# Eight heads' folded queries packed into six chunks of 128 rows, with a reordered start

**Profile.** One profiled execution on the slowest core, in us unless ns is written; L12 is line 12 of the kernel. 1 busy time (PEld: TensorE's weight loads), 2 busy tenths in 40 slices (PEclk: granted clock), 3 DMA queues, 4 the chain that ended last, 5 costly groups with the idle time before them and its releaser, 6 DMA issues.

```text
span 233.4 us, 8789 instructions; the slowest of 8 cores (231.6 to 233.4 us)
## 1 busy us (share of the span) xinstructions
PE 221.2 (95%) x3824; PEld 203.3 (87%) x3824; DVE 176.4 (76%) x362; ACT 154.7 (66%) x277; POOL 86.9 (37%) x94
## 2 busy tenths in 40 slices
PE   7789999999999989999999999999999999999980
PEld 7678899998998979999899999888989998988870
DVE  2758988878786988957977946794985577778974
ACT  2538888788687657687767878499169437646370
POOL 2017867466265440632405310442225032021342
PEclk9999999999999999999999999999999999999997
DMA  6666435024015000000000000000000000000001
GB/s 147 138 220 175 124 93 94 4 77 154 3 25 162 3 3 0 3 3 4 4 3 3 3 3 0 3 3 3 3 0 4 0 3 4 0 3 22 6 22 46
DMA packets 5768, 9.16 MB, mean 39 GB/s; under 512 B 1473, under 2 KB 3521, under 8 KB 5730
## 3 DMA queue, kind: packets, MB, share of 16 engines
q1 hardware_dynamic: 5730, 8.60, 14.1%
HBM read 8.07 MB, written 0.52 MB: 37 GB/s over the span
## 4 chain that ended last, share of the span: by engine, by line
PE 86%; DVE 6%; DMA 2%; issue 2%; ACT 2%; SPq 0%; DVEq 0%; ACTq 0%
PE ps_ring L257 15%; PE ps_ring L259 13%; PE ps_ring L258 13%; PE ps_ring L645 7%; PE ps_o L676 7%; PE ps_ring L715 7%; PE ps_s L619 6%; PE ps_s L634 4%; PE ps_ring L577 3%; PE ps_ring L718 3%; PE ps_o L696 3%; DMA raw_a<-in_wqk 2%; PE ps_ring L552 2%; PE ps_ring L533 2%; PE ps_ring L540 2%
## 5 line engine op out<-in xcount | busy, mean ns | idle before, releaser
L1241 POOL TENSOR_TENSOR prob<-prob,ssum 128x1024 f32<-128x1024 f32 (+1 forms) x24 | 39.3, 1640 | 91.4 <-DVE ssum L1123 91.4
L830 ACT ACTIVATE qk<-ps_ring 128x512 f32<-128x512 f32 (+1 forms) x69 | 40.5, 596 | 15.6 <-PE ps_ring L259 13.6
L830 ACT ACTIVATE vt<-ps_ring 128x512 f32<-128x512 f32 x48 | 27.8, 598 | 3.2 <-PE ps_ring L259 1.8
L1109 DVE TENSOR_REDUCE smax<-ps_s 128x16 f32<-128x1024 f32 (+1 forms) x24 | 25.0, 1041 | 6.5 <-PE ps_s L619 3.7
L860 ACT ACTIVATE prob<-prob 128x1024 f32<-128x1024 f32 (+1 forms) x24 | 22.0, 915 | 9.5 <-DVE prob L1116 9.3
L1121 DVE TENSOR_REDUCE ssum<-prob 128x16 f32<-128x1024 f32 (+1 forms) x24 | 24.6, 1027 | 2.0 <-ACT prob L860 1.9
L1116 DVE TENSOR_TENSOR prob<-ps_s,smax 128x1024 f32<-128x1024 f32 (+1 forms) x24 | 25.1, 1045 | 0.7
L1017 DVE TENSOR_TENSOR ot_lo<-ps_o,ot_hi 128x512 fp32r<-128x512 f32 x32 | 20.6, 684 | 3.7 <-ACT ot_hi L830 3.4
L645 PE MATMUL ps_ring<-ident,prob 128*128 128x128 f32 x160 | 21.5, 273 | 0.0
L257 PE MATMUL ps_ring<-xt_hi,w_self_lo 128*128 128x256 f32 x64 | 19.3, 302 | 2.1 <-DVE xt_lo L963 1.6
L830 ACT ACTIVATE ot_hi<-ps_o 128x512 fp32r<-128x512 f32 x32 | 17.3, 595 | 4.9 <-PE ps_o L676 4.8
(11 more groups left out here) (153 smaller groups left out, 599.2 us busy)
## 6 DMA issues: line engine op xcount, KB each, us to landing
wo_raw<-in_wo SPq DMA_DIRECT2D x2, 512.0 KB, 6.7
raw_a<-in_wqk SPq DMA_DIRECT2D x3, 256.0 KB, 5.5
raw_a<-in_wv SPq DMA_DIRECT2D x1, 512.0 KB, 5.5
raw_b<-in_wq SPq DMA_DIRECT2D x1, 512.0 KB, 6.1
raw_a<-in_wq SPq DMA_DIRECT2D x1, 512.0 KB, 4.2
raw_b<-in_w_geglu SPq DMA_DIRECT2D x1, 512.0 KB, 4.8
raw_b<-in_wo SPq DMA_DIRECT2D x1, 512.0 KB, 5.8
kt<-in_ctx SPq DMA_DIRECT2D x1, 384.0 KB, 3.8
```

Of the source, the lines that this page charges most:

```text
L830: return act.activation(dst, src, ACT.Copy)
L1109: dve.tensor_reduce(top, ps, AX_X, ALU.max).then_inc(max_done, 1)
L1241: pool.tensor_tensor(p, p, ssum[:, u % 2, 0:a.heads].unsqueeze(2).to_broadcast([P, a.heads, SEQ]), ALU.mult).then_inc(prob_ready, 1)
```

**Starting point.**

| | before |
|---|---|
| time, median of three (us) | 234.93 (234.57 to 235.3) |
| profiled execution, its own time (us) | 235.2 |
| its span, slowest core (us) | 233.4 (cores 231.6 to 233.4) |
| TensorE busy (us, share) | 221.2, 95% |
| VectorE busy | 176.4, 76% |
| ScalarE busy | 154.7, 66% |
| GpSimd busy | 86.9, 37% |
| granted TensorE clock, mean of a core | 0.991 to 0.998 |
| TensorE's share of the chain that ended last | 86% |

**Reference program.**

```python
x = cross_attention(layer_norm(x, ln1), layer_norm(x, ln1), wq1, wk1, wv1, wo1, bo1) + x   # self
x = cross_attention(layer_norm(x, ln2), context, wq2, wk2, wv2, wo2, bo2) + x
x = geglu_ffn(layer_norm(x, ln3), w_geglu, b_geglu, w_ffout, b_ffout) + x
Q = (x @ Wq).reshape(B, -1, 8, 128)          # last layer
K = (ctx @ Wk).reshape(B, -1, 8, 128)
V = (ctx @ Wv).reshape(B, -1, 8, 128)
score = einsum('bhqd,bhkd->bhqk', Q, K) / sqrt(128)
attn = softmax(where(mask, score, -inf))
out = einsum('bhqk,bhkd->bqhd', attn, V).reshape(B, -1, 1024) @ Wo + x
out = layer_norm(out, gamma, beta)
```

**Patch.** The eight folded query matrices of 96 columns become six of 128. Chunk `3c + k` holds the 96 columns of head `4c + k` and, in its last 32 columns, a third of head `4c + 3`. A ring bank takes chunk `k` and chunk `3 + k`, and two copies of ScalarE take it out: 96 rows for two heads, and 32 rows for a third of two others. All last-layer query drains are ScalarE's. The uses of the ring change their order in the late steps, exponentials move ahead of some drains, mask work and weight splits move to other places, and a head's high half is scaled and rounded by ScalarE from PSUM while VectorE scales after it. For the first group's first two chunks all products with the high half of the input come first, those with its low half after them; TensorE waits for its own earlier chunk ahead of the fourth and seventh.

```diff
--- before.py
+++ after.py
@@ -39,7 +39,7 @@
         self.name, self.first, self.heads, self.kw, self.ctx, self.scale = name, first, heads, kw, ctx, scale
         self.narrow = heads == 16
 
-        self.fills = ([0, 1, 2, 3], [4, 5, 6, 7]) if self.narrow else ([0, 1], [2, 3])
+        self.fills = ([0, 1, 2, 3], [4, 5, 6, 7]) if self.narrow else ([0, 1], [2])
 
         self.wide = heads * SEQ
 
@@ -117,6 +117,7 @@
 STATS_AT = {norm_slots(m)[0]: m for m in NORMS}
 ROWS_AT = {norm_slots(m)[1]: m for m in NORMS}
 ONES_AT = {(LAST.first - 1, 2): 0, (LAST.first, 2): 1}
+MASK_AT = {(2, 1): 0, (3, 1): 1, (4, 1): 2, (5, 1): 3, (6, 1): 4}
 BIAS_AT = {(0, 0): 0, (0, 1): 1} | {(m - 2, 3): m for m in range(2, FFN_NORM)} | {(m - 2, 2): m for m in range(FFN_NORM, END_NORM)}
 
 
@@ -185,7 +186,8 @@
     if late(v):
         if p == 0 and attn(v + 1) is LAST:
             uses.append(("head", v + 1))
-        return uses + (value_uses(u) if p == 1 else []) + turn
+        vals = value_uses(u) if p == 1 else []
+        return (uses + vals if projected(v, p) is None else vals + uses) + turn
     return uses + fills(v, p)[0:2] + turn + FOLDS.get((v, s), [])
 
 
@@ -195,7 +197,7 @@
     if f is not None:
         ffn = [("up", f, 0), ("up", f, 1)] if p == 1 else [("ffn_head", f)]
     if late(v):
-        uses = q[0:1] + ffn + q[1:2] if p == 1 else val + q + ffn
+        uses = q[0:1] + ffn + q[1:2] if p == 1 else val + q[0:1] + ffn + q[1:2]
     elif p == 1:
         uses = q[2:3] + val[0:1] + ffn + q[3:4] + val[1:2]
     else:
@@ -230,9 +232,7 @@
 SELF_SPLITS, QK_SPLITS = 6, 4
 
 COLS, BIAS_COL = 16, 8
-SPLITS = {(0, 1): ("wo1", 0), (0, 2): ("wo1", 1), (0, 3): ("ctx", 0), (1, 0): ("ctx", 1), (1, 1): ("q", 0), (1, 2): ("k", 0), (1, 3): ("q", 1), (2, 0): ("k", 1),
-          (2, 1): ("v", 0), (2, 3): ("v", 1), (3, 1): ("wg", 0), (3, 2): ("wg", 1),
-          (4, 1): ("wo2", 0), (4, 3): ("wo2", 1)}
+SPLITS = {(0, 1): ("wo1", 0), (0, 3): ("wo1", 1), (1, 0): ("ctx", 0), (1, 1): ("ctx", 1), (1, 2): ("q", 0), (1, 3): ("k", 0), (2, 0): ("q", 1), (2, 1): ("k", 1), (3, 0): ("v", 0), (3, 1): ("v", 1), (4, 0): ("wo2", 0), (4, 1): ("wo2", 1), (4, 3): ("wg", 0), (5, 0): ("wg", 1)}
 SPLIT_AT = {job: n for n, job in enumerate(SPLITS.values())}
 PART = {"q": 0, "k": 8, "v": 16}
 
@@ -245,7 +245,7 @@
     if use[0] == "query":
         if attn(use[1]) is LAST:
 
-            return use[2] < 2 or use[2] == 2 and ffn_group(use[1] - 1) is None
+            return True
         return use[2] % 2 == 0 or use[1] > 0
     if use[0] == "turn":
         return not narrow(use[1]) or use[2] == 0 or use[1] == LATE_TURN
@@ -325,7 +325,7 @@
         w_split = {a.name: hi_lo(f"w_{a.name}", [P, 24, P]) for a in (SELF, CROSS)}
         wo_raw = sb("wo_raw", [P, 8, D])
         wo_t = {"self": hi_lo("wo_self", [P, 8, D]), "cross": [w[:, 16:24, :] for w in w_split["self"]]}
-        fold_qk = hi_lo("fold_qk", [P, LAST.heads, CD])
+        fold_qk = hi_lo("fold_qk", [P, 6, P])
         wg_t = [w[:, 0:8, :] for w in w_split["self"]]
         fold_vo = [w[:, 8:16, :] for w in w_split["self"]]
         wf_t = sb("wf_t", [P, FC, P])
@@ -437,9 +437,10 @@
             kind, c = use
             bank = ring_bank(use)
             if kind == "fold_qk":
-                ps = bank[:, 0:4 * CD].rearrange("p (k r) -> p k r", k=4)
-                mm = [(ps[:, k, :], wq_last[:, 4 * c + k, :], wk_last[:, 4 * c + k, :]) for k in range(4)]
-                return ps, mm, [w[:, 4 * c:4 * c + 4, :] for w in fold_qk]
+                ps = bank[:, 0:3 * P].rearrange("p (k r) -> p k r", k=3)
+                mm = [(ps[:, k, 0:CD] if k < 3 else ps[:, :, CD:P], wq_last[:, 4 * c + k, :], wk_last[:, 4 * c + k, :])
+                      for k in range(4)]
+                return ps, mm, [w[:, 3 * c:3 * c + 3, :] for w in fold_qk]
             ps = bank[0:CD, :].rearrange("p (k r) -> p k r", k=4)
             mm = [(ps[:, k, :], wv_last[:, 4 * c + k, :], wo_last[:, 4 * c + k, :]) for k in range(4)]
             return ps, mm, [w[0:CD, 4 * c:4 * c + 4, :] for w in fold_vo]
@@ -586,8 +587,8 @@
                     ring_read(pe, [("head", v)])
                 if v == SELF.first and k % 2 == 0:
                     pe.wait_ge(self_low, k // 2 + 1)
-                    if k > 0:
-                        ring_filled(pe, ("query", v, k - 1))
+                if v == SELF.first and k in (3, 6):
+                    ring_filled(pe, ("query", v, k - 1))
                 if v == CROSS.first and k == 0:
                     pe.wait_ge(split_low, SPLIT_AT[("k", 1)] + 1)
                 if v == LAST.first and k == 0:
@@ -597,11 +598,35 @@
                 for j in range(2):
                     if a.narrow:
                         of, width = (keys, a.kw) if j else (rows, P)
-                        w, tall = [w[0:width, 2 * k + j if a is SELF else 8 * j + k, :] for w in w_split[a.name]], P
+                        w = [w[0:width, 2 * k + j if a is SELF else 8 * j + k, :] for w in w_split[a.name]]
                     else:
-                        of, w, tall = rows, [w[:, 2 * k + j, :] for w in fold_qk], a.kw
-                    last = matmul3(pe, ring_bank(use)[0:tall, j * TOK:(j + 1) * TOK], w, of)
+                        of, w = rows, [w[:, 3 * j + k, :] for w in fold_qk]
+                    last = matmul3(pe, ring_bank(use)[:, j * TOK:(j + 1) * TOK], w, of)
                 last.then_inc(ring_done, 1)
+
+            def first_queries(v):
+
+                x_hi, x_lo = (f[:, v % 2, :] for f in xt)
+                uses = [("query", v, 0), ("query", v, 1)]
+
+                def parts(use, j):
+                    at = 2 * use[2] + j
+                    return ring_bank(use)[:, j * TOK:(j + 1) * TOK], w_split["self"][0][:, at, :], w_split["self"][1][:, at, :]
+
+                pe.wait_ge(self_low, 1)
+                pe.wait_ge(ring_high, HIGHS[("head", v)] + 1)
+                for use in uses:
+                    ring_empty(pe, use)
+                    for j in range(2):
+                        out, w_hi, w_lo = parts(use, j)
+                        pe.matmul(out, w_hi, x_hi, start=(j == 0), stop=False)
+                        pe.matmul(out, w_lo, x_hi, start=False, stop=False)
+                ring_read(pe, [("head", v)])
+                for use in uses:
+                    for j in range(2):
+                        out, w_hi, _ = parts(use, j)
+                        last = pe.matmul(out, w_hi, x_lo, start=False, stop=(j == 1))
+                    last.then_inc(ring_done, 1)
 
             def scores(u):
                 v, p = divmod(u, 2)
@@ -733,7 +758,7 @@
                     if s % 2 == 0:
                         for w in scored(v, s):
                             scores(w)
-                        if ffn:
+                        if ffn and (not late(v) or projected(v, p) is None):
                             gates(f)
                         if late(v):
                             if p == 0 and attn(v + 1) is LAST:
@@ -744,6 +769,10 @@
                                     if v == LAST_STEP:
 
                                         turn(("turn", u - 1 + use[2], 0))
+                                if ffn and projected(v, p) is not None:
+                                    gates(f)
+                        elif v + 1 == SELF.first and p == 0:
+                            first_queries(v + 1)
                         else:
                             for use in q[0:2]:
                                 queries(use)
@@ -765,13 +794,13 @@
                                 values(use)
                         for use in q[0:1]:
                             queries(use)
+                        if p == 0 and f is not None:
+                            head(("ffn_head", f))
                         if ffn:
                             up(("up", f, 0))
                             up(("up", f, 1))
                         for use in q[1:2]:
                             queries(use)
-                        if p == 0 and f is not None:
-                            head(("ffn_head", f))
                     else:
                         for use in q[2:3]:
                             queries(use)
@@ -806,8 +835,10 @@
             if a.narrow:
                 copy(qk[:, par, k, :], ring_bank(use)[:, :]).then_inc(ring_release(use), 1)
             else:
-                copy(yt[0:a.kw, par, :, 2 * k * SEQ:(2 * k + 2) * SEQ].rearrange("p b (h i) -> p b h i", h=2),
-                     ring_bank(use)[0:a.kw, :].rearrange("p (h b i) -> p b h i", h=2, b=BPG)).then_inc(ring_release(use), 1)
+                for rows, of, head in ((slice(0, CD), slice(0, CD), k), (slice(32 * k, 32 * k + 32), slice(CD, P), 3)):
+                    ins = copy(yt[rows, par, :, :].rearrange("p b (s h i) -> p b s h i", s=2, h=4)[:, :, :, head, :],
+                               ring_bank(use)[of, :].rearrange("p (s b i) -> p b s i", s=2, b=BPG))
+                ins.then_inc(ring_release(use), 1)
 
```

(33 more changed lines are left out.)

**Outcome.** The edit saved 1.6% of the run time.

The changed kernel takes 231.28 us, the kernel before 235.12: a ratio of 0.9835 with a 95% interval of 0.9816 to 0.9854, so 3.8 us less.

A forecast was written before the change was run, and what follows sets the result against it. TensorE was taken as the bound, busy nearly all of 36 to 220 us. 234.9 - 2.8 + 0.4 - 1.6 = 230.9, taken as 231.1 us for small new waits; range 229.6 to 233.2.

The forecast's parts named there:

- 2.8 us less matmul time: Last layer's query projections on TensorE: 18 matmuls of 24 left in each of four groups, 24 x 0.117 = 2.8 us off.
- 0.4 us given back in the last group: Last group: scores already waited 0.28 us for the last drain; two serial drains on ScalarE give back some 0.4 us.
- 1.6 us gained at the start: Start: high parts first, TensorE begins near 7.34 us, one pipeline drain and a ScalarE pass go; 1.6 us for all.
- 0.2 us for small waits: Small new waits from the moved weight splits, whose last weights load later: 231.1 us taken in place of 230.9.
- ScalarE's doubled drains fit in most groups: Last-layer query drains: 3.6 us a group on ScalarE, busy about two thirds of the time, so they fit in most groups.

**Why the time came out as forecast, though two terms were off and two were missing.**

The kernel went from 235.12 to 231.28 us, ratio 0.9835 (0.9816 to 0.9854). The forecast was 231.1, from three terms: 2.8 us less matmul time, 0.4 us given back in the last group, 1.6 us gained at the start. I added 0.2 us for small waits and started from 234.9. The total was hit because errors cancelled, which is luck. By the mean spans (a core's first to last instruction, mean of the cores) the stretches with last-layer queries, the start and the first output projection came out 1.8 us worse than I forecast (0.6, 0.6 and 0.65), and what I had not forecast, the wait near 85 us, the end of the program and small differences elsewhere, gave 1.9 us (1.1, 0.6 and 0.2).

**The main cause is the packing in a kernel bound by TensorE.** Six chunks in place of eight took 24 matmuls of 128x256 out, and these start 0.117 us apart at the full clock, so 2.8 us of TensorE's time went. The packing alone, put on the kernel before, took 233.4 us against 235.08. With all of the change but the packing, the mean span of the cores fell by only 0.8 of the 3.9 us. So most of the gain needs the packing, but it is neither the whole nor all matmul time: with the packing alone the stretches that hold the last layer's queries became 0.9 us shorter, and another 0.6 us came from a faster end of the program, while 0.35 us went at the first output projection. Beside the other edits the packing made the last-layer stretches 1.5 us shorter (43.73 us with everything but the packing, 42.25 with it; 44.03 before).

**The step "ScalarE's doubled drains fit in most groups" missed.** I priced the drains by ScalarE's mean load of two thirds and gave back only 0.4 us. In the whole change 2.8 us of matmuls became 1.5 us in those stretches; another 0.3 us came from the other edits. Two new waits of 0.4 us stand before the feed-forward's last product, which takes the third query chunk's bank now that a group uses the ring one time less; that bank's drain stands on ScalarE behind a load of the exponential's table (1.28 us) and the exponential (1.06 us). A third wait, of 0.56 us, is for VectorE's residual: TensorE got there sooner, VectorE did not. Against them stands one old wait of 0.28 us that went, in the last group: 2.8 - 0.8 - 0.56 + 0.28 = 1.7, near the 1.5 measured. The load of the table agrees with the Trainium skill, "ScalarE: Activation LUTs", section "What ACT_TABLE_LOAD costs", which gives about 1283 ns for it. Giving the third drain to VectorE did not help: the kernel took 232.15 us, as VectorE's gated products then started later and the same product waited for them.

With the packing alone in the old order, two waits of together 1.0 us stood in another place, before the gate products, because the feed-forward head's rounding came behind the doubled drains. These waits are absent in the whole change, where the head's rounding comes first. In the old order the packing was worth 0.9 us in those stretches, and 1.5 us beside the other edits. That fits the new order of steps as what makes it worth more, but no kernel had that order as its only difference.

**In the last group the size was nearly right and the cause was not.** Its third chunk now takes six matmuls (0.7 us) less, and I gave back 0.4 us for its two serial drains. The stretch became 0.41 us shorter (6.11 to 5.70). But the scores no longer wait for the drains; what took the rest is the wait of 0.56 us for VectorE ahead of the heads' output (0.7 + 0.28 - 0.56 = 0.42).

**The term for the start was too large, and lost again.** I forecast 1.6 us; the first scores came 1.0 us sooner (16.08 to 15.05, mean of the cores). On the slowest core the first product started at 7.94 and not at the 7.3 us that I had taken from the weights: its operand was ready at 7.19 us, and the transposes and twelve warm-up records still held TensorE. In the mean of the cores it came 0.7 us sooner (8.24 to 7.55). Then 0.85 us went again at the first output projection (10.56 to 11.41 us). I had named only "small new waits" for the moved weight splits, and 0.2 us. TensorE stopped there for up to 1.6 us in the middle of a pass, for nothing that the profile names. With the splits at their old places that stretch was 10.56 to 10.58 us on all six cores at full clock, so in the changed kernel the stop needs the moved splits: the loads behind them (output weights of the second layer, masks, feed-forward weights) then run later against TensorE's work. But the moved splits are not its only cause. With the packing alone, and the old splits, the stretch took 10.92 to 11.11 us on six of eight cores.

What the traces of all eight kernels share is the time of one packet near the start of this stretch, in q8, TensorE's instruction queue (TensorE has 7,600 of the program's 8,747 instructions, and q8 most of the instruction bytes). Counted from the start of the fourth scores, where the stretch begins, the packet had landed after 0.5 to 1.55 us on 16 cores at full clock, and all of these took 10.56 to 10.58 us. On the other 40 it landed after 1.8 to 3.7 us, and they took 10.81 to 12.65 us, about 1 us more for each us that it was later. On 35 of these the timeline shows the stop as an idle time of more than 0.15 us, and on each of them TensorE went on 1.2 to 1.6 us after the packet had landed, whether it had stood for 0.17 us or for 1.82. So the late packet is very probably the stop's mechanism. It is not shown outright, as no run moved the packet alone, and why it came late with the packing alone stays open. The size of the packets agrees with the Trainium skill, "Runtime: NRT & Kernel Launch", section "Instruction fetch mechanics", by which each sequencer fetches its program in 16 KiB blocks through a DMA queue of its own; 30 packets of q8 with 0.49 MB are 16 KB each.

**I missed 1.1 us near 85 us.** The projections there had waited 0.8 us for the low half of a head's output on the slowest core, and up to 1.0 us on the others. VectorE had done four mask instructions of together 2.7 us ahead of the scaling, on 128x8 values. With these alone put back, the stretch took 9.78 us, against 9.15 in the changed kernel and 10.16 before: so the moved mask is worth 0.6 us of this. The other 0.4 us I put down to the new scaling, where ScalarE's pass (0.38 us) no longer stands between VectorE's two; no kernel had the scaling as its only difference. The 2.7 us are not the mask's work: the two-input one of the four took 1.75 us while GpSimd multiplied probabilities (82.11 to 84.02 us) and ended with it, the next took 0.66 us beside GpSimd's next operation; at their new places, with GpSimd idle, the same two took 0.15 and 0.17 us. That agrees with the Trainium skill, "SBUF — State Buffer", section "Who interferes with whom", by which a VectorE operation with two SBUF inputs waits for a running GpSimd operation that reads SBUF. The wait was in the trace before, and I had read it as part of the start.

**I missed the end of the program.** From the last scores to the end of the span the kernel before took 15.97 to 16.61 us and the changed one 15.54 to 15.71, with the same work on all engines. In the kernel before a packet of the instruction queue q14 started within 0.1 us of the end of the last store's issue, on every core, and kept a DMA engine for 0.4 to 1.5 us; on one core that was at 230.1 us and for 1.4 us, and the store landed 1 us later than in the changed kernel. The packing takes seven VectorE drains out, and q14 then has 7 packets and not 8. Seven idle memsets on VectorE brought the eighth packet back, and the tail went to 15.8 to 17.1 us. With six more VectorE instructions than the changed kernel (the third drain moved there) the eighth packet came too, but 0.8 to 1.1 us behind the issue of the last store, and the tail was 15.6 to 15.8 us. So what counts is when the packet comes.

**What to carry to other kernels.**

Count the matmuls and price them by the distance of their starts: packing a short output dimension (96) to the full 128 pays per matmul left out, if TensorE is the bound. Then look which use takes over whose bank when a ring gets one use shorter, and what stands before that drain on its engine; a mean load of the engine doesn't tell it. Do not add up what parts of a change measured alone: here the two parts gave 1.3 and 0.8 us of mean span alone and 3.9 together. A gain of less than half a per cent needs the stretches compared on all cores, because the program's length and the time of the loads move packets of the instruction queues.

**What the runs showed of the hardware that I had not expected.**

- An instruction packet that comes just as the last store is issued costs 0.4 to 1.0 us at the end (16.0 to 16.6 us of tail against 15.6), and up to 1.5 us with seven memsets put in. The number of packets goes with the VectorE instructions: 361 and 362 gave 8, 355 gave 7.
- A VectorE operation on 128x8 values took 1.75 us beside GpSimd's multiplication of the probabilities and 0.15 us at a place where GpSimd was idle. Both traces below are timelines, the first of the kernel before (VectorE, then GpSimd), the second of the changed kernel's core 4.

```profile
82.29 1.75 DVE L1095 TENSOR_TENSOR last_eps<-row_eps 128x8 f32<-128x8 f32 x1
...
82.11 1.91 POOL L1241 TENSOR_TENSOR prob<-prob,ssum 128x1024 f32<-128x1024 f32 x1 [3.37 <-DVE ssum L1123]
```

```profile
128.85 0.15 DVE L1137 TENSOR_TENSOR last_eps<-row_eps 128x8 f32<-128x8 f32 x1
129.04 0.17 DVE L1139 TENSOR_SCALAR row_eps<-last_eps 128x8 f32<-128x8 f32 x1
```

- TensorE stopped for up to 1.8 us in the middle of a pass, with no semaphore to wait for, on cores where a 16 KB packet of its program landed late, 1.8 us or more after the fourth scores had started; it went on 1.2 to 1.6 us after the packet (35 cores of six kernels).
- The seven memsets also made some stretches of the first two layers 0.08 to 0.13 us longer, on all cores. This stays open too.
